# Two-layer block with a routed expert layer, one core: one tile table from tile 72 on, and closing work placed between the tiles

**Trace summary.** How to read it: one execution, slowest core, us unless ns; L and a number is a source line. 1 busy time by engine, 2 the same in 40 slices (tenths; PEclk the granted TensorE clock), 3 DMA queues, 4 the chain that set the end, 5 groups by cost and what they waited for, 6 DMA issues and landing times.

```text
span 628.1 us, 15242 instructions
## 1 busy us (share of the span) xinstructions
PE 528.2 (84%) x3350; PEld 440.9 (70%) x3350; DVE 383.9 (61%) x1790; ACT 351.8 (56%) x1027; POOL 328.1 (52%) x342
## 2 busy tenths in 40 slices
PE   1587767699999899999999999999999799999500
PEld 1265555477777777777887888888888688888500
DVE  4697787767777887767656554444444244444367
ACT  3788776665666675656444454545454345555730
POOL 4232146654555656456654004778787307726763
PEclk9767887788999999999999999999999899999955
DMA  9435788760776346657323112333334313323236
GB/s 204 105 101 203 256 284 276 237 219 31 239 247 202 100 156 228 211 195 211 77 77 78 44 48 75 97 97 92 96 98 97 82 48 94 98 56 81 76 97 175
DMA packets 84038, 86.22 MB, mean 137 GB/s; under 512 B 10985, under 2 KB 58354, under 8 KB 83954
## 3 DMA queue, kind: packets, MB, share of 16 engines
q1 hardware_dynamic: 75762, 68.40, 36.6%
q0 software_dynamic: 8192, 16.86, 9.7%
HBM read 27.99 MB, written 57.22 MB: 136 GB/s over the span
## 4 chain that ended last, share of the span: by engine, by line
PE 67%; DVE 12%; ACT 6%; issue 6%; POOL 4%; DMA 2%; SPq 1%; POOLq 0%; DVEq 0%; ACTq 0%
PE ps L640 17%; PE ps L603 9%; PE ps L604 8%; PE ps L605 8%; PE ps L628 8%; PE ps L724 4%; DVE H L1423 3%; PE ps L591 2%; PE ps L721 2%; POOL H L536 2%; PE ps L580 2%; PE ps L748 2%; DVE drive L1111 2%; PE ps L782 2%; ACT xnT L912 1%
## 5 line engine op out<-in xcount | busy, mean ns | idle before, releaser
L507 POOL DMA_INDIRECT x_sorted<-xr,pos x128 | 125.7, 982 | 88.6 <-DVE pos L1165 54.2
L1031 DVE TENSOR_TENSOR hid_m<-act_m,ps 128x512 f32<-128x512 f32 x136 | 93.5, 688 | 97.1 <-PE ps L605 81.5
L640 PE MATMUL ps<-Wd,hT 128*128 x1088 | 146.5, 278 | 6.1 <-DVE xeT_lo L1037 5.2
L640 PEld LDWEIGHTS ps<-Wd,hT 128*128 128x128 f32 x1088 | 132.5, 192 | 9.2 <-issue 8.3
L603 PE MATMUL ps<-W,xeT_hi 128*128 x272 | 126.2, 464 | 5.3 <-issue 4.2
L837 ACT ACTIVATE act_m<-ps 128x512 f32<-128x512 f32 x136 | 81.3, 598 | 81.7 <-PE ps L605 81.7
L536 POOL DMA_INDIRECT H<-y_sorted,pos x64 | 60.7, 948 | 92.9 <-DMA y_sorted<-y_out 76.2
L604 PE MATMUL ps<-W,xeT_hi 128*128 x272 | 108.5, 399 | 0.0
L605 PE MATMUL ps<-W,xeT_lo 128*128 x272 | 108.2, 398 | 0.0
L849 ACT COPY hT<-ps 128x512 f32<-128x512 f32 x136 | 79.8, 587 | 21.3 <-PE ps L628 20.5
L843 ACT CAST xeT_hi<-ps 128x128 fp32r<-128x128 f32 x136 | 35.9, 264 | 89.5 <-PE ps L591 89.0
(11 more groups left out here) (155 smaller groups left out, 747.5 us busy)
## 6 DMA issues: line engine op xcount, KB each, us to landing
y_sorted<-zero SPq DMA_DIRECT2D x66, 512.0 KB, 4.0
stage_in<-x_sorted SPq DMA_DIRECT2D x136, 64.5 KB, 2.0
y_sorted<-y_out SPq DMA_DIRECT2D x136, 64.0 KB
X<-in_L_attn_x_dram SPq DMA_DIRECT2D x16, 256.0 KB, 7.1
out_dram<-H SPq DMA_DIRECT2D x32, 128.0 KB, 2.2
stage_in<-in_L_ffn_wg_dram SPq DMA_DIRECT2D x8, 256.0 KB, 4.3
stage_in<-in_L_ffn_wu_dram SPq DMA_DIRECT2D x8, 256.0 KB, 3.3
stage_in<-in_L_ffn_wd_dram SPq DMA_DIRECT2D x8, 256.0 KB, 3.3
```

Of the source, the lines that this page charges most:

```text
L507: pool.indirect_dma_start(out=x_sorted, out_offset=bass.IndirectOffsetOnAxis(ap=pos[:, w, GT * g + k:GT * g + k + 1], axis=0), in_=xr[:, g ...
L640: last = pe.matmul(ps[:, XY, Y:Y + D], hT[:, n % 2, k * P:(k + 1) * P], Wd[:, bass.ds((listed[n] * IC + k) * D, D)], start=k == 0, stop=k ...
L1031: dve.tensor_tensor(hid_m[:, n % 2, :], act_m[:, n % 2, :], ps[:, up_bank(n), :], ALU.mult).then_inc(hid_ok, 1)
```

**Timings so far.**

| What | Before |
|---|---|
| median of 3 runs | 630.76 us |
| profiled execution: its time, its span | 629.93 us, 628.1 us |
| PE busy | 528.2 us (84%) |
| DVE, ACT, POOL busy | 383.9, 351.8, 328.1 us |
| granted clock, mean | 0.918 |
| PE in the stretch 590 to 600 us, 600 to 610 us | 1.15 us, 0.00 us |
| one square of 128x128 on ACT (mean; 48 after the tiles) | 0.294 us, and 0.188 us for its read of the sum, partly under the next |
| one step of `finish` on DVE (mean; 64) | 0.345 us |
| gap of 4.3 us on PE at 490.7 us, released by | DMA stage_in<-x_sorted |
| clearing of the lists' ends, sync queue, 479 to 488 us | 8 DMAs over 8.33 us |

**Reference program.**

```python
def attn(x, A, B_w, Wo, bo):
    exp_decay = jnp.exp(-jnp.minimum(A, 10.0))
    Bx = jnp.einsum('bsi,ni->bsn', x, B_w)
    def step(state, bx_t):
        state = jnp.tanh(exp_decay * state + bx_t)
        return (state, state)
    _, h = jax.lax.scan(step, init, jnp.swapaxes(Bx, 0, 1))
    return jnp.einsum('bsn,on->bso', jnp.swapaxes(h, 0, 1), Wo) + bo

def moe(x_flat):                       # E = 8 experts, I = 512, K = 2
    top_v, top_i = jax.lax.top_k(x_flat @ gate_w.T, K)
    probs = jax.nn.softmax(top_v)
    combine = jnp.einsum('tk,tke->et', probs, jax.nn.one_hot(top_i, E))
    for e in range(E):
        hidden = silu(x_flat @ wg[e].T) * (x_flat @ wu[e].T)
        acc += combine[e][:, None] * (hidden @ wd[e].T)
    return acc

x = x + layernorm(attn(layernorm(x)))
return x + layernorm(moe(layernorm(x)))
```

**Modification.** Tiles 72 to 135 come in one table in place of three. Its steps are taken at groups 10, 12, 14, 15 and 16, and each step counts every tile that its groups begin (rounded up), not only those that they fill. The holds of this table are computed between the tiles of the last round. Squares, variances and powers of seven pairs of groups, and scaling and stores of six or five of them, go into the loop over the tiles at fixed tile numbers; before some gathers the mix of the group before comes first.

```diff
-    COUNTED = (2, 4, 8, 10, 12, 14, NG)
-    FIRST_TILE = (0, 8, 24, 56, 72, 88, 104, MT)
+    COUNTED = (2, 4, 8, 10, NG)
+    FIRST_TILE = (0, 8, 24, 56, 72, MT)
...
+    STARTED = (10, 12, 14, 15, NG)
+    STEP_COUNT = COUNTED[:NF - 1] + STARTED
+    NS = len(STEP_COUNT)
+    STEPS_OF = [(f,) for f in range(NF - 1)] + [tuple(range(NF - 1, NS))]
+    COUNTS_AT = {COUNTED[f] + 4: f for f in range(NF - 1)}
+    COUNTS_AT.update({15: NF - 1, 16: NF, 18: NF + 1, 19: NF + 2, 20: NF + 3})
...
+    SQUARES_AT = (96, 99, 102, 105, 109, 117, 129)
+    FINISH_AT = (103, 107, 111, 115, 119, 128)
+    OUT_AT = (114, 118, 122, 126, 130)
+    ALONE_MIX = (10, 12, 14, 15)
+    POWERS = {8: (0, 1), 9: (2,), 10: (3,), 11: (4,), 12: (5,), 14: (6,), 15: (7,)}
...
@@ sync engine
             for n in range(MT):
                 if n >= XB:
                     store_rows(n - XB)
                 table_ready(n)
                 load_rows(n)
                 clear(NW - 2 + n)
+                if n in OUT_AT:
+                    store_out(OUT_AT.index(n))
             for n in range(MT - XB, MT):
                 store_rows(n)
-            for b in range(NG // 2):
+            for b in range(len(OUT_AT), NG // 2):
+                store_out(b)
@@ GpSimd
+            def powers(g):
+                for b in POWERS.get(g, ()):
+                    pool.wait_ge(f_ve, 2 * (b + 1))
+                    cols = slice(2 * GT * b, 2 * GT * (b + 1))
+                    pool.tensor_tensor(fr[:, cols], fv[:, cols], half[:], ALU.pow).then_inc(f_rs, 1)
             gather(0)
             for g in range(1, NG):
-                gather(g)
-                mix(g - 1)
+                if g in ALONE_MIX:
+                    mix(g - 1)
+                    powers(g - 1)
+                    gather(g)
+                else:
+                    gather(g)
+                    mix(g - 1)
+                    powers(g - 1)
             mix(NG - 1)
-            for b in range(NG // 2):
-                pool.wait_ge(f_ve, 2 * (b + 1))
-                ...
+            powers(NG - 1)
@@ TensorE
-            pe.wait_ge(table_ok, 2 * NF)
             for n in range(FIRST_ALONE, TURNS):
                 turn(n)
@@ ScalarE
+            def squares(g):
+                act.wait_ge(mixed, g + 1)
+                for k in range(1, GT):
+                    j = GT * g + k
+                    wait_for(act, f_sq, 3 * g + k - 4)
+                    at = (3 * g + k) % 4 * P
+                    act.activation(xnT[:, at:at + P], H[:, j, :], ACT.Square, accum_out=sq[:, j:j + 1]).then_inc(f_sq, 1)
             for n in range(FIRST_ALONE, TURNS):
                 ...
-            for g in range(NG):
-                ...
+                for i in range(2):
+                    if n - i in SQUARES_AT:
+                        squares(2 * SQUARES_AT.index(n - i) + i)
+            for g in range(2 * len(SQUARES_AT), NG):
+                squares(g)
@@ VectorE
-            def finish(b):
+            def finish(b, pairs=range(GT)):
                 dve.wait_ge(f_rs, b + 1)
-                for j in range(2 * GT * b, 2 * GT * (b + 1)):
-                    ...
+                for i in pairs:
+                    for j in range(2 * GT * b + 2 * i, 2 * GT * b + 2 * i + 2):
+                        dve.scalar_tensor_tensor(out=H[:, j, :], in0=H[:, j, :], scalar=fr[:, j:j + 1],
+                                                 in1=X[:, j, :], op0=ALU.mult, op1=ALU.add).then_inc(f_ok, 1)
             for n in range(FIRST_ALONE, TURNS):
                 ...
+                if k == 0:
+                    table_made(NF - 1)
-                for i in range(4 * k, min(4 * k + 4, LASTS)):
+                for i in range(LPT * k, min(LPT * k + LPT, LASTS)):
                     lasts_step(i)
                 ...
+                if n - 1 in SQUARES_AT:
+                    spread(SQUARES_AT.index(n - 1))
+                if n - 2 in SQUARES_AT:
+                    scaled(SQUARES_AT.index(n - 2))
+                for b, at in enumerate(FINISH_AT):
+                    if at <= n < at + GT:
+                        finish(b, (n - at,))
-            spread(0)
-            scaled(0)
-            for b in range(NG // 2):
-                if b + 1 < NG // 2:
-                    spread(b + 1)
-                    scaled(b + 1)
-                finish(b)
+            for b in range(len(SQUARES_AT), NG // 2):
+                spread(b)
+                scaled(b)
+            for b in range(len(FINISH_AT), NG // 2):
+                finish(b)
```

More of the change, by code:

```diff
@@ L73, in build @@
     XB, YB, PACK = 8, 4, 4
+    NH = 6
     SPARE = E * CAP
@@ L87, in build, with done_by @@
         assert TPR * (COUNTED[f + 1] + 6 - R0) <= FIRST_TILE[f + 1] and 8 * COUNTED[f] <= FIRST_TILE[f + 1] + 8
-    STEPS_OF = [(f,) for f in range(NF - 1)] + [(NF - 1, NF)]
+    STARTED = (10, 12, 14, 15, NG)
[4 more added lines that the diff above has]
+    COUNTS_AT.update({15: NF - 1, 16: NF, 18: NF + 1, 19: NF + 2, 20: NF + 3})
+    assert all(c >= STEP_COUNT[h] + 4 for c, h in COUNTS_AT.items()) and len(COUNTS_AT) == NS
+    SQUARES_AT = (96, 99, 102, 105, 109, 117, 129)
[3 more added lines that the diff above has]
+    POWERS = {8: (0, 1), 9: (2,), 10: (3,), 11: (4,), 12: (5,), 14: (6,), 15: (7,)}
+    def done_by(g):
+        return 8 * min(n for n in STARTED if n > g) + E + YB + 4
+    assert all(n >= done_by(2 * b + 1) for b, n in enumerate(SQUARES_AT))
+    for b, n in enumerate(FINISH_AT):
+        g = min(m for m in POWERS if b in POWERS[m])
+        assert n >= done_by(g if g + 1 in ALONE_MIX else g + 1) and n > SQUARES_AT[b] + 2
+    assert all(m >= n + 8 for m, n in zip(OUT_AT, FINISH_AT))
     RW, PROB = D + 1, D
@@ L147, in build @@
         last_f, last_p, last_d = (sb(n, [E, NG]) for n in ("last_f", "last_p", "last_d"))
-        jump = sb("jump", [E, NF])
+        jump = sb("jump", [E, NS - 1])
         last_m = sb("last_m", [NG, 1])
@@ L179, in build @@
         tail = sb("tail", [1, E], I32)
[L182 to L185, removed]
+        full = sb("full", [E, NS + 1])
+        fresh, start, late_by, end = (sb(n, [E, NS]) for n in ("fresh", "start", "late_by", "end"))
+        base = sb("base", [E, NS])
+        whole = sb("whole", [E, NS], I32)
         after = sb("after", [E, MT])
-        holds = sb("holds", [E, 3, MT])
+        holds = sb("holds", [E, NH, MT])
         rows = sb("rows", [1, MT], I32)
@@ L294, in build @@
         ST, TR, LP, LQ = 0, 16, 128, 160
-        LASTS = 6 + 2 * NF
+        LASTS = 6 + 2 * (NS - 1)
+        LPT = 5
         def table_out(f):
             n = FIRST_TILE[f + 1] - FIRST_TILE[f]
-            return [ps[0:1, BX, TR + h * n:TR + h * n + n] for h in range(2)]
+            bank, at = (BX, TR) if f < NF - 1 else (GR, LQ + NG)
+            return [ps[0:1, bank, at + h * n:at + h * n + n] for h in range(2)]
         def at_step(s):
@@ L425, in store_rows, with store_out @@
                 sp.dma_start(y_sorted[bass.ds(rows_of(n), P), :], y_out[:, n % YB, :]).then_inc(y_st[n % YB], 16)
+            def store_out(b):
+                sp.wait_ge(f_ok, 2 * GT * (b + 1))
+                for s in range(TPT):
+                    sp.dma_start(out[:, 2 * b * S // NG:2 * (b + 1) * S // NG, :]
+                                 .rearrange("b (g q k) d -> q b g (k d)", q=TPT, k=GT)[s],
+                                 H[s * NB:(s + 1) * NB, 2 * GT * b:2 * GT * (b + 1), :]
+                                 .rearrange("p (g k) d -> p g (k d)", k=GT)).then_inc(out_ok, 16)
             sp.wait_ge(w_t, NW)
@@ L545, in mix @@
                                    ).then_inc(mixed, 1)
+            def powers(g):
[3 more added lines that the diff above has]
+                    pool.tensor_tensor(fr[:, cols], fv[:, cols], half[:], ALU.pow).then_inc(f_rs, 1)
             gather(0)
             for g in range(1, NG):
-                gather(g)
-                mix(g - 1)
+                if g in ALONE_MIX:
[6 more added lines that the diff above has]
+                    powers(g - 1)
             mix(NG - 1)
-            for b in range(NG // 2):
-                pool.wait_ge(f_ve, 2 * (b + 1))
-                cols = slice(2 * GT * b, 2 * GT * (b + 1))
-                pool.tensor_tensor(fr[:, cols], fv[:, cols], half[:], ALU.pow).then_inc(f_rs, 1)
+            powers(NG - 1)
         @block.tensor
@@ L691, in table_rows @@
                     for h in steps:
-                        last = pe.matmul(at, (base[:, h:h + 1], ecol[:, 0:1])[what], holds[:, h % 3, t0:t1],
+                        last = pe.matmul(at, (base[:, h:h + 1], ecol[:, 0:1])[what], holds[:, h % NH, t0:t1],
                                          start=h == steps[0], stop=h == steps[-1])
@@ L760, in in_round @@
                               start=True, stop=True).then_inc(cn_mm, 1)
-                if table_at(c - 1) is not None:
+                if table_at(c - 1) is not None and table_at(c - 1) < NF - 1:
```

(79 more changed lines are left out.)

**After the run.** Faster: a run takes 2.8% less time than it did.

| What | Before | After |
|---|---|---|
| median, all runs of the first comparison | 629.15 us (4 runs, 627.49 to 634.27) | 612.76 us (4 runs, 610.62 to 614.35) |
| ratio, 95% interval | | 0.9721 (0.9684 to 0.9758) |
| span of the profiled execution | 628.1 us | 612.5 us |
| PE, DVE, ACT, POOL busy | 528.2, 383.9, 351.8, 328.1 us | 527.7, 387.3, 351.9, 328.5 us |
| VectorE begins to copy tile 131 | 582.1 us | 585.2 us |

The busy times hardly differ: nothing was taken out, the work was moved. In the profiled executions the kernel is 15.6 us shorter. The part behind the last mix lost 18.8 us, and the last mix itself ends 3.2 us later. The profiled execution of the kernel after (614.35 us) is the slowest of its four, so it shows a little less gain than the medians, 16.4 us.

The account below looks back on a forecast made before the run. TensorE was taken to bound the kernel up to the end of the tiles, with GpSimd, then VectorE behind them. The sum was 630.8 - 19 - 1 + 3 - 2 = 611.8, rounded to 611 us, between 603 and 621 us.

Parts of the forecast that it names:

- The tail: Behind the last mix: six of eight rounds leave the end, some 9 us in place of 28 us, 19 us less.
- The last mix: After group 15's gathers: the last mix ends at 596 to 602 us, likeliest 1 us earlier than before.
- Two microseconds from fewer tables: In the loop of the tiles: fewer tables give 2 us back.
- The clearing at its old price: Clearing of the lists' ends moves from tile 104 to 72 and costs its 4 us there.
- Three microseconds of waits for placed work: Among the tiles: placed work ahead of GpSimd's mix or power holds its engine and TensorE, costing 3 us.

**Why the prediction was right, and where its terms were off.**

The prediction was 611 us with a range of 603 to 621; 612.76 us was measured, 16.4 us less than the 629.15 us before. It was right in what it rests on, the work taken off the end. That it came so close is partly luck. It counted three small shifts in the middle of the kernel, 1 us earlier for the last mix, 3 us of waits and 2 us back from fewer tables, which add up to nothing. None of the three came as counted, and the last mix, which should not have moved by their sum, came 3.2 us later. And it counted from 630.8 us, while the median before fell to 629.15 us with one more run: the gain that it gave is 19 us, and the medians show 16.4 us.

**The main cause.** After the last group had been gathered and its two results added (the last mix), the kernel before still had eight rounds of power and scaling to do, with seven variances between them, and its end came 28.1 us behind the last mix. In the changed kernel it comes 9.3 us behind it. These 18.8 us are the gain, less the 3.2 us by which the last mix itself came later. That it is the placing that gives it was shown by doing each part alone. With the new table alone the kernel took 632.02 us beside 630.82 us before (ratio 1.0015, 0.9987 to 1.0042); with the placed work alone, on the old tables, it took 616.52 us beside the same 630.82 us. And with scaling and stores of three of the six pairs of groups back behind the tiles it took 619.65 us: 6.3 us more behind the last mix, 2.1 us for each pair. What stays open is whether the scalings had to go between the tiles. In that last kernel VectorE stood idle for 8.35 us before the last mix, with the three pairs' powers there, and took the scalings after it only because they stand behind the last pair's variance in its order. A kernel with them behind the tiles but ahead of that variance was not tried.

**The tail, right.** The prediction counted some 9 us in place of 28 us, 19 us less; the profile shows 9.3 in place of 28.1. It could be read from the chain of the kernel before: the last variance, two rounds of scalings of about 2.1 us each, and a last store of about 4 us. Only the last of the two rounds has to wait for the last mix. The seventh pair's power was there at 585.84 us, and VectorE was idle for 8.55 us before the last mix; but since the last power runs under the first round and ends at 606.19 us, taking that round out would give a few tenths of a us at most (an estimate from these times).

**The last mix, wrong.** The prediction let it end 1 us earlier, within 596 to 602 us; it ended at 603.2 us, 3.2 us later. The order of the tiles did make groups 10 and 13 complete earlier, as predicted, but that frees GpSimd, not the end. In the kernel before, GpSimd came to the last gather without a pause (0.16 us idle). With the new table alone it stood there for 11.36 us, and in the changed kernel for 4.70 us, waiting for the last tiles to be stored. So in the changed kernel the last mix goes by the tiles.

Two things made it late. First, tile 131, the last of the row of four that the last group waits for, was 3.1 us later than before: 1.1 us of it stood already at tile 0, 0.8 us came up to tile 56, and 1.2 us behind, at the clearing of the lists' ends. (The start at tile 0 differs by up to 2.9 us between the profiled executions of all kernels, so its 1.1 us can't be put down to the change. In the other two kernels with the new table and the clearing in one piece the last mix ended 1.1 and 2.2 us later than before.) Second, the store of this tile took long to arrive. Of its 16 parts, 15 had landed by 587.78 us, and the last one landed at 589.57 us, 1.8 us behind them.

That the end follows the tiles was shown by spreading the eight clearing transfers: the pause of the tiles went, tile 131 came 4.4 us earlier and its store took 0.6 us less, which are the 5.0 us by which the span fell. That kernel took 608.42 us, 4.3 us less than the changed one.

The room that the new order gives to GpSimd is not without use. The placed powers and mixes take up part of it (11.36 us become 4.70 us). On the old tables, with the same work placed, GpSimd had no room left (0.19 us) and set the last mix itself, 1.7 us later than in the changed kernel.

**Two microseconds from fewer tables, wrong.** The round before tile 56 now holds the five steps of the last table. Tiles 50 to 56 took 19.5 us in place of 18.8: 18.8 us in both kernels with the old tables, 19.45 to 19.51 us in all five with the new one. That it is these five steps that cost the 0.7 us was not tried by itself. With the new table alone the kernel was not faster at all.

**The clearing at its old price, nearly.** The eight transfers moved from tile 104 to tile 72. The prediction had 4 us in both places. Over four tiles the pause cost 5.7 us before (17.02 us for tiles 99 to 103, where four undisturbed ones take 11.36 us) and 6.9 us after (18.25 us for tiles 66 to 70).

**Three microseconds of waits for placed work, absent, but for a reason.** The prediction feared that the first pair's power comes as late as the tile that wants it. In the changed kernel TensorE had no pause there: 135 to 136 matmuls in every 20 us. When the clearing pause was taken away, VectorE did wait 2.70 us for that power at step 103 of the loop, and a tile took 5.05 us in place of 2.84 there; the sixth pair's power cost a like wait near tile 126. So the reading was right, and the pause of TensorE some 30 tiles earlier had hidden it. With the scalings placed two tiles later these waits were gone; they had cost the tiles 2.6 us together.

So of the gain that the sum gave for one execution, 19 us, the profiled executions show 15.6 us. The difference of 3.4 us is made up like this: the last mix took 4.2 us of it (3.2 us later in place of 1 us earlier) and the tail 0.2 us, and the two terms that didn't come, 3 us of waits and 2 us back, gave 1 us in return. The step that was wrong is that an earlier GpSimd makes an earlier end.

**What to carry to other kernels.**

Count what is serial behind the last arrival, and move what belongs to earlier arrivals under the stage that is bound elsewhere: this pays by what leaves the tail, here 18.8 us, and it cost the tiles nothing here, where the engines that took it had room in each tile and what they wait for was already there. Look also at the order inside the tail: work that is ready but stands behind a wait in its engine's order is serial too, and here VectorE was idle for 8.55 us before the last mix. Freeing an engine earlier pays only if its last input comes earlier too, or if other work takes up the room; with the new table alone the last gather simply waited. Work placed at fixed places leans on the pace of two engines, so taking a pause away from one of them can turn hidden slack into new waits, and a part of the second gain is lost: here 2.6 us of the tiles' time. Moving the places two tiles later took the waits away, but the time hardly moved (608.28 against 608.42 us), since the end then depended on other small delays.

**What the runs showed of the hardware.**

A gather of 128 rows shows 0.94 us on GpSimd, but the data of the last gather had landed only 2.49 us after its start (the chain of the kernel after), and the mix started then. The Trainium skill, page "Perfetto Trace Analysis", section "DMA Instruction — SWDGE (GPSIMD)", says that such an instruction's profiled end is when its descriptors have been written, not when the data has moved. The trace agrees, with 0.94 us against 2.49 us.

The transfers of the clearing take 0.33 to 0.34 us each on the sync queue, and they follow each other every 1.09 us: the reading of the row number from memory (0.27 us) and the steps around it stand between them. Eight of them took 8.0 us in the kernel after (8.33 us before), and the tiles lost 6.9 and 5.7 us by it. The output stores between the tiles, which have no row to read, took 1.85 us for four in most cases.

The last gather of the kernel after began 5.4 us after VectorE had begun to copy tile 131, while in the kernel before, at tile 123, the same took 3.6 us. The four other kernels with the new table show 4.8 to 5.4 us. The store of a tile lands in 16 parts, and GpSimd's first gather followed the last part by 0.96 to 0.97 us in all six. In the kernel before the 16 parts of tile 123 landed within 0.2 us (561.79 to 561.98 us). In the five kernels with the new table the last part of tile 131 came 1.2 to 1.8 us behind the other fifteen. In each of the five, and not in the kernel before, a load of 16,384 bytes of instructions (queue q8 in the profile) ran for 1.2 to 1.4 us while the store was on its way, and the late part landed 1.04 to 1.06 us after this load had ended. The DMA queues of the kernel after, 585.2 to 591 us:

```profile
q1 hardware_dynamic: 288, 0.13, 8.3%
q8 instruction: 1, 0.02, 1.5%
```

It is not a single case. In the traces of all seven kernels, 322 stores of tiles behind 400 us have all 16 landings on record. An instruction load of 0.9 us or more ran beside 40 of them, and in 28 of these the last part came over 0.5 us late; of the 282 others, 3 did. So a load of instructions can hold up one sixteenth of a store, and a wait for this store takes the whole delay: here 1.8 us on the way to the end of the kernel. That the load and the late part share one of the 16 DMA engines fits these times, but the traces don't name the engine, and this is not shown.
